# The last normalisation, the token and weight preparation, the ternary layer and the store merged into one unrolled stage

## What was changed

The loads of the raw ternary weights are issued at the start of the sparse attention, into memory that no buffer of that stage uses, and seven of the eight sets of moments are taken by VectorE behind each addition to `X` there. The five blocks that follow become one block, unrolled over the tiles. In it:

- VectorE takes the last moments, normalises two tiles (`EARLY`), rounds them, copies six of the first 16 weight pieces, and then takes the steps of the other six tiles; GpSimd normalises and rounds those six. The normalised tokens are no longer turned in FP32.
- TensorE turns the 16 gate and up pieces through a ring of six banks, the two early tiles among them, then starts the gate and up products. The eight pieces of the down weights are turned one behind each column group of the first two tiles.
- ScalarE makes 18 of the 24 piece copies: ten of the first 16, and all eight of the down weights.
- TensorE's order for tile t is the groups 0, 1, 2 of tile t+1, the turn of tile t, group 3 of tile t+1, the turn of the rounded tokens of tile t+2, and the out product of tile t. ScalarE keeps the same order.
- GpSimd no longer copies the tokens and factors of a tile into buffers for the loop.
- Each tile is stored when its addition is done.

The diff, cut to its core (most removed lines are in the code above):

```diff
-def sparse_attention(nc, g, w):
+def sparse_attention(nc, g, w, loads):
...
     with nc.Block() as block:
+        @block.sync
+        def _(sp):
+            loads(sp)
+
         @block.gpsimd
         def _(pool):
...
                 dve.wait_ge(out_full, t + 1)
                 nc.vector.tensor_tensor(g.X[:, t, :], g.X[:, t, :], out[:, :], ALU.add).then_inc(x_done, 1)
+                if t > 0:
+                    dve.wait_ge(x_done, t)
+                    nc.vector.bn_stats(g.stats[:, t - 1, :], g.X[:, t - 1, :]).then_inc(stats_done, 1)
...
+                         flat.rearrange("(r p) n -> p r n", p=P)).then_inc(g.ternary_loaded[i], 16)
+
+    return loads
...
+PIECES, PIECE = 8, 1024
+FIRST = 2 * PIECES
+RING = 6
+
+
+def copied_by_vector1(k):
+
+
+EARLY = 2
+
+
+def ternary_layer(nc, g, w, out):
...
+    def weight_bank(k):
+
+        return (g.bank[k % RING] if k < FIRST else (out_bank, x_bank)[k % 2])[:, :].bitcast(BF16)
+
...
+    def copied(eng, k):
+
+        by = int(copied_by_vector1(k))
+        eng.wait_ge(weight_copied[by], TERNARY_COPIES[by][k])
+
+    def x_turn_bank(t):
+
+        return (x_bank, out_bank)[t] if t < EARLY else x_bank
+
     with nc.Block() as block:
+        @block.sync
+        def _(sp):
+            rows = out.rearrange("b t d -> (b t) d").rearrange("(n p) d -> p n d", p=P)
+            for t in range(TILES):
+                sp.wait_ge(x_done, t + 1)
+                sp.dma_start(rows[:, t, :], g.X[:, t, :]).then_inc(g.out_stored, 16)
+            sp.wait_ge(g.out_stored, 16 * TILES)
+
+        @block.gpsimd
+        def _(pool):
+            pool.wait_ge(rstd_done, 1)
+            for t in range(EARLY, TILES):
+                nc.gpsimd.tensor_scalar(g.XN[:, t, :], g.X[:, t, :], g.mean_var[:, t, 0:1], g.rstd[:, 2, t:t + 1],
+                                        ALU.subtract, ALU.mult).then_inc(pool_normed, 1)
+            pool.wait_ge(steps_done, 2 * STEPS)
+            for t in range(EARLY, TILES):
+                nc.gpsimd.tensor_scalar(g.XN[:, t, :], g.XN[:, t, :], w.xinv[:, t:t + 1], 127.0, ALU.mult,
+                                        ALU.min).then_inc(pool_scaled, 1)
+                pool.wait_ge(pool_scaled, t - EARLY + 1)
...
         @block.tensor
         def _(pe):
+            def turn_weights(k):
+
                 i, j = k // PIECES, k % PIECES
                 if j == 0:
+                    pe.wait_ge(g.ternary_loaded[i], 16)
+                if k >= FIRST + 2:
+                    copied(pe, k - 2)
+                elif k >= FIRST:
+                    pe.wait_ge(x_copied, EARLY)
+                elif k >= RING:
+                    copied(pe, k - RING)
+                bank = weight_bank(k)
                 for c in range(PIECE // P):
                     at = j * PIECE + c * P
                     last = nc.tensor.transpose(bank[:, c * P:(c + 1) * P], w.raw[i][:, at:at + P], g.ident16[:, :])
...
+            def turn_tokens(t):
+
+                if t < EARLY:
+                    pe.wait_ge(rounded, t + 1)
+                else:
+                    pe.wait_ge(pool_rounded, t - EARLY + 1)
+                    if t == EARLY:
+                        copied(pe, 3 * PIECES - 1)
+                    else:
+                        pe.wait_ge(x_copied, t)
+                bank = x_turn_bank(t)[:, :].bitcast(BF16)
                 for c in range(CH):
...
+            def gate_up(t, r):
+
+                if r == 0:
+                    pe.wait_ge(x_copied, t + 1)
+                if t * R1 + r >= 2:
+                    pe.wait_ge(hidden_done, t * R1 + r - 1)
+                for bank, weight in ((gate[r % 2], w.gateT), (up[r % 2], w.upT)):
+                    for kc in range(CH):
+                        last = nc.tensor.matmul(bank[:, :], w.x16T[:, kc, t * P:(t + 1) * P], weight[:, kc, r * 512:(r + 1) * 512],
+                                                start=kc == 0, stop=kc == CH - 1)
+                last.then_inc(gate_up_full, 1)
+
...
+            def turn_hidden(t):
+
                 pe.wait_ge(h_ready, t + 1)
...
+            for k in range(FIRST):
+                turn_weights(k)
+                if k == FIRST - 3:
+                    for t in range(EARLY):
+                        turn_tokens(t)
+            for k in range(FIRST - RING, FIRST):
+                copied(pe, k)
+            for r in range(R1):
+                gate_up(0, r)
+                turn_weights(FIRST + r)
+            for t in range(TILES):
+                for r in range(R1):
+                    if t < LAST:
+                        gate_up(t + 1, r)
+                    if t == 0:
+                        turn_weights(FIRST + R1 + r)
+                    if r == 2:
+                        turn_hidden(t)
+                if t + EARLY < TILES:
+                    turn_tokens(t + EARLY)
+                out_product(t)
 
...
+            for k in range(FIRST):
+                if not copied_by_vector1(k):
+                    copy_weights(k)
+                if k == FIRST - 2:
+                    for t in range(EARLY):
+                        copy_tokens(t)
+            for r in range(R1):
+                silu(0, r)
+                copy_weights(FIRST + r)
+            for t in range(TILES):
+                for r in range(R1):
+                    if t < LAST:
+                        silu(t + 1, r)
+                    if t == 0:
+                        copy_weights(FIRST + R1 + r)
+                    if r == 2:
+                        copy_hidden(t)
+                if t + EARLY < TILES:
+                    copy_tokens(t + EARLY)
 
...
+            def moments():
+
+                nc.vector.bn_stats(g.stats[:, LAST, :], g.X[:, LAST, :]).then_inc(stats_done, 1)
+                for t in range(TILES):
+                    if t == LAST:
...
+            def token_steps(k):
+
+                lo, hi = ((0, EARLY), (EARLY, TILES))[k]
+                for t in range(lo, hi):
+                    if k == 0:
+                        dve.wait_ge(normed, t + 1)
+                    else:
+                        dve.wait_ge(pool_normed, t - EARLY + 1)
+                    nc.vector.tensor_reduce(w.amax[:, t:t + 1], g.XN[:, t, :], AX.X, ALU.max,
+                                            apply_absolute_value=True).then_inc(amax_done, 1)
...
+            moments()
+            for t in range(EARLY):
+                nc.vector.tensor_scalar(g.XN[:, t, :], g.X[:, t, :], g.mean_var[:, t, 0:1], g.rstd[:, 2, t:t + 1],
+                                        ALU.subtract, ALU.mult).then_inc(normed, 1)
+            token_steps(0)
+            for t in range(EARLY):
+                nc.vector.tensor_scalar(g.XN[:, t, :], g.XN[:, t, :], w.xinv[:, t:t + 1], 127.0, ALU.mult,
+                                        ALU.min).then_inc(scaled, 1)
+            for t in range(EARLY):
+                dve.wait_ge(scaled, t + 1)
+                nc.vector.tensor_scalar(w.x16[:, t, :], g.XN[:, t, :], WHOLE, WHOLE, ALU.add, ALU.subtract).then_inc(rounded, 1)
+            for k in range(FIRST):
+                if copied_by_vector1(k):
+                    dve.wait_ge(weight_turned, k + 1)
+                    nc.vector.tensor_copy(*weight_copy(k)).then_inc(weight_copied[1], 1)
+            token_steps(1)
+            hidden(0)
+            for t in range(TILES):
+                nc.vector.tensor_scalar(w.hmax[:, 3:4], w.hmax[:, 1:2], g.mean[:, 2:3], None, ALU.mult).then_inc(worth_done, 1)
+                if t < LAST:
+                    hidden(t + 1)
+                add_out(t)
 
...
@@ -2448,21 +2541,18 @@
     def ternary_buffers():
         w = Group()
         w.raw = [a(f"f1_raw{i}", [P, INTER1 * CH], BF16, 2) for i in range(3)]
-        after_weights = a.top
-        a.top = a.top - 3 * INTER1 * CH * 2
-        w.x16 = a("f1_x16", [P, TILES, D], BF16, 2)
-        w.x16T = a("f1_x16T", [P, CH, TOK], BF16, 2)
-        w.x = a("f1_x", [P, CH, P], BF16, 2)
+        raw_start, a.top = a.at["f1_raw0"], stage_start
+        w.gateT, w.upT = (a(f"f1_{n}", [P, CH, INTER1], BF16, 2) for n in ("gateT", "upT"))
+        w.downT = a("f1_downT", [P, IC1, D], BF16, 2)
         w.silu, w.h = (a(f"f1_{n}", [P, INTER1], F32) for n in ("silu", "h"))
         w.h16, w.hT = (a(f"f1_{n}", [P, INTER1], BF16, 2) for n in ("h16", "hT"))
         w.y = a("f1_y", [P, D], F32)
-        a.top = after_weights
-        w.gateT, w.upT = (a(f"f1_{n}", [P, CH, INTER1], BF16, 2) for n in ("gateT", "upT"))
-        w.downT = a("f1_downT", [P, IC1, D], BF16, 2)
         w.amax, w.xstep, w.xinv = (a(f"f1_{n}", [P, TILES], F32) for n in ("amax", "xstep", "xinv"))
         w.worth = a("f1_worth", [P, 2, TILES], F32)
-        w.worth_now = a("f1_worth_now", [P, 2, 1], F32)
         w.hmax = a("f1_hmax", [P, 4], F32)
+        assert a.top <= raw_start
+        w.x16 = a.over("f1_x16", [P, TILES, D], BF16, "XNT")
+        w.x16T = a.over("f1_x16T", [P, CH, TOK], BF16, "XNT", TILES * D * 2)
         return w
 
```

(190 more changed lines are left out.)

## What the kernel has to compute

```python
def _layernorm(x, axis=-1, eps=1e-05):
    m = jnp.mean(x, axis=axis, keepdims=True)
    v = jnp.var(x, axis=axis, keepdims=True)
    return (x - m) / jnp.sqrt(v + eps)
...
    def _L1_ffn_ref(x, w_gate, w_up, w_down):
        def _weight_quant(w):
            scale = 1.0 / jnp.clip(jnp.mean(jnp.abs(w)), 1e-05)
            wq = jnp.clip(jnp.round(w * scale), -1.0, 1.0) / scale
            return w + jax.lax.stop_gradient(wq - w)

        def _act_quant(x):
            scale = 127.0 / jnp.clip(jnp.max(jnp.abs(x), axis=-1, keepdims=True), 1e-05)
            xq = jnp.clip(jnp.round(x * scale), -128.0, 127.0) / scale
            return x + jax.lax.stop_gradient(xq - x)

        def _bitlinear(x, w):
            return jnp.einsum('bsi,oi->bso', _act_quant(x), _weight_quant(w))
        gate = jax.nn.silu(_bitlinear(x, w_gate))
        up = _bitlinear(x, w_up)
        return _bitlinear(gate * up, w_down)
...
    x = x + _L0_xattn_ref(...)
    x = x + _L0_attn_ref(...)
    x = x + _L0_ffn_ref(...)
    x = x + _L1_xattn_ref(_layernorm(x, axis=-1), ctx_1024, ctx_1024)
    x = x + _L1_attn_ref(...)
    x = x + _L1_ffn_ref(_layernorm(x, axis=-1), L1_ffn_w_gate, L1_ffn_w_up, L1_ffn_w_down)
    return x
```

## Where the time went without the edit

| quantity | value |
|---|---|
| time, median of 3 runs | 1667.21 us (1666.99 to 1671.73) |
| the profiled execution: its own time | 1663.56 us |
| its span in the trace | 1661.8 us |
| mean granted TensorE clock | 0.953 of full speed |
| busy: TensorE matmul | 1439.6 us (87%) |
| busy: VectorE | 1117.3 us (67%) |
| busy: ScalarE | 621.2 us (37%) |
| busy: GpSimd | 150.9 us (9%) |

### Profiler output for the unedited kernel

The page is one execution under the profiler, slowest core; times in us unless marked ns, Lnnn a source line. Parts: engine busy times, 40 slices in busy tenths (PEclk is TensorE's granted clock), DMA queues, the critical chain, the costliest instruction groups (busy, mean ns, idle before and its releaser), DMA issues. The chain is left out here.

```text
span 1661.8 us, 33522 instructions
## 1 busy us (share of the span) xinstructions
PE 1439.6 (87%) x13860; PEld 949.9 (57%) x13874; DVE 1117.3 (67%) x2291; ACT 621.2 (37%) x1285; POOL 150.9 (9%) x178
## 2 busy tenths in 40 slices
PE   6999999999999986997675999999698977795786
PEld 3677777777777763344645444444355553685342
DVE  5477777777888776604875767756477773757575
ACT  2454455444544522231033110110388871234332
POOL 2300000000000000400020000000000012340000
PEclk9999999999999997999888899999799998897999
DMA  6344434435445334000005000000445511004001
GB/s 243 121 163 141 152 130 166 139 126 182 160 156 166 116 109 133 0 0 3 4 1 209 0 1 0 0 0 0 180 176 208 204 55 45 2 2 152 0 0 51
DMA packets 55333, 153.60 MB, mean 92 GB/s; under 512 B 11885, under 2 KB 16749, under 8 KB 49050
## 3 DMA queue, kind: packets, MB, share of 16 engines
q1 hardware_dynamic: 50074, 134.82, 23.6%
q0 software_dynamic: 5120, 16.78, 2.6%
HBM read 117.73 MB, written 33.85 MB: 91 GB/s over the span
## 5 line engine op out<-in xcount | busy, mean ns | idle before, releaser
L731 ACT ACTIVATE l0x_prob<-l0x_prob,l0x_negmax 128x512 f32<-128x512 f32 x128 | 91.0, 712 | 114.9 <-DVE l0x_negmax L805 114.9
L589 PE MATMUL bank<-l0x_upper_v,l0x_ctxT 128*128 128x512 f32 x256 | 106.1, 414 | 2.0 <-DVE l0x_V L784 2.0
L576 PE MATMUL bank<-l0x_ctxT,l0x_upper_k 128*128 128x512 f32 x256 | 106.7, 417 | 1.3 <-PEq L271 1.3
L1100 DVE CUSTOM_DVE_ANT_0 l1x_prob<-bank,l1x_zeros 128x512 f32<-128x512 f32 x128 | 80.8, 687 | 32.7 <-PE bank L997 32.7
L591 PE MATMUL bank<-l0x_upper_v,l0x_ctxT_lower 128*128 128x512 f32 x256 | 100.9, 394 | 0.0
L578 PE MATMUL bank<-l0x_ctxT,l0x_lower_k 128*128 128x512 f32 x256 | 100.7, 393 | 0.0
L590 PE MATMUL bank<-l0x_lower_v,l0x_ctxT 128*128 128x512 f32 x256 | 100.6, 393 | 0.0
L577 PE MATMUL bank<-l0x_ctxT_lower,l0x_upper_k 128*128 128x512 f32 x256 | 100.2, 391 | 0.0
L1010 PE MATMUL bank<-ident,l1x_prob 128*128 128x128 f32 x512 | 80.7, 286 | 12.9 <-ACT l1x_prob L1063 10.1
L1063 ACT ACTIVATE l1x_prob<-l1x_prob,l1x_negmax 128x512 f32<-128x512 f32 x128 | 91.2, 715 | 0.8 <-DVE l1x_negmax L1100 0.8
L1737 ACT ACTIVATE f_silu<-bank 128x512 f32<-128x512 f32 (+1 forms) x24 | 13.5, 561 | 197.2 <-PE bank L1691 197.2
(11 more groups left out here) (272 smaller groups left out, 3119.1 us busy)
## 6 DMA issues: line engine op xcount, KB each, us to landing
l0x_ctx<-in_ctx SPq DMA_DIRECT2D x16, 1024.0 KB, 5.2
turned_context<-l0x_whole POOLq DMA_DIRECT2D x64, 256.0 KB, 2.4
l1x_KT<-turned_context SPq DMA_DIRECT2D x16, 1024.0 KB, 7.0
l1x_ctx<-in_ctx SPq DMA_DIRECT2D x16, 1024.0 KB, 4.8
fp_weight<-l0x_weight_piece SPq DMA_DIRECT2D x24, 352.0 KB, 4.8
f_raw<-fp_weight SPq DMA_DIRECT2D x3, 2816.0 KB, 17.4
l0x_abs_piece<-in_L_ffn_w_gate SPq DMA_DIRECT2D x16, 512.0 KB, 4.3
l0x_abs_piece<-in_L_ffn_w_up SPq DMA_DIRECT2D x16, 512.0 KB, 5.5
```

Source lines behind the costliest of these rows:

```text
L576: nc.tensor.matmul(bank[:, :], w.upper_k[:, kc, cols], c, start=kc == 0, stop=False)
L589: nc.tensor.matmul(bank[:, :], c, w.upper_v[:, kc, :], start=kc == 0, stop=False)
L731: nc.scalar.activation(w.prob[r][:, :], w.prob[r][:, :], ACT.Exp, scale=-1.0, bias=w.negmax[:, p:p + 1], accum_out=w.rowsum[:, b % 2, p:p ...
L1100: nc.vector.tensor_tensor_reduce(prob(k, r)[:, :], score[r][:, :], w.zeros[:, :], 1.0, 3e38, ALU.add, ALU.min, w.negmax[:, p:p + 1]).then_ ...
```

## Expected

Serial preparation, the ternary layer's TensorE-VectorE loop and the store were taken to bound the kernel's end; 29 - 2.5 - 0.5 - 7.5 + 5 = 23.5 us off 1667.2 gave about 1644 us, range 1635 to 1656.

## On the chip

The kernel now needs 1.4% less time.

The changed kernel takes 1642.92 us, median of 4 runs (1641.65 to 1647.27), against 1667.1 us (1662.24 to 1671.73); the ratio is 0.986 with a 95% interval of 0.9826 to 0.9894. That is 24.2 us less by the medians; the forecast was 23.5.

A forecast was written before the change was run, and what follows sets the result against it.

The forecast's parts named there:

- The preparation gets 29 us shorter: Attention's last addition to first gate product: ten ScalarE piece copies, one 0.5 us token copy, start near 1511.5, 29 us earlier.
- Eight more copies of weight pieces by ScalarE: Behind the first two tiles of the ternary layer, between ScalarE's silus: an estimated 2.5 us lost in all.
- rival: Ternary layer: longer idle halves TensorE's clock in seven periods, late GpSimd holds first tiles 6 us; near 1674; slower 0.03.
- Seven sets of moments in the attention: Sparse attention, where VectorE has idle time: taking seven sets of moments there may cost 0.5 us.
- The turn of one tile between groups 2 and 3 of the next: Ternary layer's loop of TensorE and VectorE: the 1.06 us turn enters it, losing 7.5 us over seven periods.
- The store saves 5 us: Kernel end, 9.5 us after the last addition: only the last tile is left to store, an estimated 5 us saved.

## Afterwards

### Why the prediction was right

The main cause of the gain: the last normalisation, the weight turns and the token rounding, blocks one after the other before, run side by side in one block. The time from the last addition of the attention to the first product of the ternary layer fell from 42.3 to 13.8 us. The lengths of this stretch tell its parts, each from one trace:

| kernel | preparation, us |
|---|---|
| before | 42.3 |
| before, with the weights loaded and the moments taken early | 38.6 |
| changed, with the weights loaded late | 21.7 |
| changed, with all moments taken late | 17.5 |
| changed, with the layer's old order of work | 15.5 |
| changed | 13.8 |

The last two have the same code in this stretch; the granted clock fell to 0.57 for 4 us of one and not in the other. So differences of 1 or 2 us between these lengths mean little.

With both early, merging is worth 38.6 - 13.8 = 24.8 us. That holds more than the overlap: TensorE no longer turns the normalised tokens in FP32, which took it 6.47 us before, and six of the eight tiles and the eight pieces of the down weights are now prepared beside the first products. No run tells these parts from one another.

```profile
1505.92 6.47 PE L250 MATMUL bank<-ident,XN 128*128 128x128 f32 x32 [8.47 <-DVE XN L230]
```

The early loads save nothing in separate blocks, where the weight stage started at a meeting of the engines and not at a load, but 7.9 us in the merged block, which would begin with them. Loads and moments moved early without merging left the time at 0.9995 of before (0.9975 to 1.0015).

Step by step:

- **The preparation gets 29 us shorter, with ScalarE's ten piece copies as the longest chain.** Measured 28.5. ScalarE copied from 1505.68 to 1516.72 nearly without a pause, and TensorE's first product waited for its token copies, so the size was right. (The sum names one token copy of 0.5 us; its start of 1511.5 holds with the two that are made, 1.08 us.) But another path, which the sum left out, ended later still. GpSimd needed 13.44 us to normalise six tiles, and VectorE takes the steps of these tiles ahead of its first product; it began that product at 1520.99, 2.0 us after ScalarE's silu for it was ready. That GpSimd's path was only this little longer is luck.
- **Eight more copies of weight pieces by ScalarE beside the first two tiles cost 2.5 us.** The stretch to group 2 of the third tile (its third group of gate and up columns) grew by 3.5 us, of which one period's growth of 0.67 belongs to the turn below; 2.9 are left. The size held by luck, for its make-up was another. 0.8 us is VectorE's wait for GpSimd: from the first product to group 2 of the first tile 5.42 us passed, against 4.58 before. It was 4.55 and 4.56 in two runs of the changed kernel where the first product came later and VectorE did not wait: one with the old order in the layer, one with the loads issued late. 0.7 us is VectorE's slower work beside GpSimd in the next two tiles (two roundings of 1.51 and not 1.23 us, a scaling of 1.40 and not 1.29). About 1.4 us are left for the turns and copies themselves. The prediction had GpSimd only in its rival, holding the first tiles for 6 us.
- **Seven sets of moments in the attention cost 0.5 us.** The attention did take 1.3 us longer (64.2 to 65.5 us), but with the moments put back it took 66.7, so no run shows that it is they that cost. Putting them back lost 3.7 us of preparation.
- **The turn of one tile between groups 2 and 3 of the next loses 1.06 us in each of seven periods.** Right in kind: with the old order alone put back into the changed kernel the period of one tile fell from 13.54 to 12.65 us, and the time was 0.98 of the kernel before (0.977 to 0.983) where the changed kernel had 0.986 (0.9826 to 0.9894). Wrong in two sizes, besides 7 x 1.06 being 7.4 and not 7.5. The turn costs 0.89 us in the loop, not the 1.06 us that its row shows, since its start overlaps the end of the products ahead of it. And the period to compare with is 12.65 us, not the 12.87 of the hardware loop: unrolled, without the per-tile copies, the same order is 0.2 us faster (which of the two saves it, no run tells). So the period grew by 0.67 us against before, 4.7 us in seven periods and not 7.5.
- **The store saves 5 us.** Measured 6.4: from the last addition to the end 9.5 us before and 3.1 after.
- **The rival: half the clock in every period, and slower than before.** It did not come: the products of the steady periods kept their 1.04 us for four. A lower clock showed at the second tile, as it had before, and newly at the end: the last turn ran behind an idle of 3.4 us at a mean granted clock of 0.58 and took 1.89 us instead of 1.07, and the last stretch took 17.5 us before and 19.3 after. The two other traces with the new order had this idle too, and the last turn and the product behind it took 6.0 to 6.4 us together in all three; they took 4.7 before and with the old order, where the idle was 1.6 and 1.5 us. So this too is a price of the new order. An idle of this length did not always bring it: with the old order 3.13 us of idle in the second tile were followed by a granted clock of 1.00.

By the traces the errors nearly cancel: the attention 0.8 us worse, the preparation 0.5 worse, the store 1.4 better, and the loop with its first and last tiles 8.7 us longer against 10.0 forecast. Inside these 8.7 the terms are further off: 4.7 us for the turn instead of 7.5, 2.9 for the first tiles, and 1.1 for the last turns, which the forecast did not have. So that the time came out within 1 us of the forecast is in part luck.

What stays open: why the attention took 1.3 us longer. It took 64.2 and 64.7 us in the two traces without loads beside it, and 65.5 to 66.7 us in the four with them. The granted clock of its first two stretches of 12 us was 0.61 and 1.00 before and 0.57 and 0.86 after. With the loads alone moved behind it the clock was nearly as after, 0.58 and 0.86, and it took 64.7: some 0.8 us seem to go with the loads. That rests on single traces, and the rest has no cause shown.

### What to carry to other kernels

A chain of short blocks with a meeting of all engines behind each is worth merging where different engines are the limit of each block: look at the sum of the blocks' lengths against the longest single engine's work in them. Moving a load earlier shows its worth only when something would wait for it; here it was worth nothing before the merge and 8 us after it, so single parts of a change cannot be judged one by one in the old order. And when a loop runs through two engines, read the chain of waits for one period before putting any work between its links: 1 us of TensorE work moved to an earlier slot cost 0.89 us a tile, though TensorE had idle time in every period; with it put back the end of the kernel took 7.8 us less, some 6 of them from this. And follow every engine that the next stage waits for, not only the busiest: here the work that was moved to GpSimd ended last.

### What the runs showed of the hardware

GpSimd was far slower at an operation of two steps on one tensor, with scalars per partition or constants, than at a plain subtraction of two tensors. The groups of instructions of the changed kernel on GpSimd, 1504 to 1570 us (busy us, mean ns of one, idle before):

```profile
L2163 POOL TENSOR_SCALAR f_x<-XN 128x512 bf16<-128x512 f32 x6 | 13.5, 2251 | 0.5
L2156 POOL TENSOR_SCALAR XN<-X,mean_var,rstd 128x512 f32<-128x512 f32 x6 | 13.4, 2250 | 18.7 <-DVE rstd L2324 18.7
L2160 POOL TENSOR_SCALAR XN<-XN,f_xinv 128x512 f32<-128x512 f32 x6 | 12.6, 2100 | 1.9 <-DVE f_worth L2343 1.5
```

In the same trace the attention's subtraction of two tensors of this shape took 1.04 us, and VectorE did the normalisation in 3.74/8 = 0.47 us a tile in the kernel before. The Trainium skill's "GPSIMD Engine Reference", section "Engine selection", calls one-input operations roughly line-rate; the trace does not agree: these took about five times as long as VectorE's (2.25 us against 0.47 for the normalisation).

The two engines also slowed each other. VectorE's timeline beside GpSimd's normalisation in the changed kernel:

```profile
1506.04 1.38 DVE L2379 TENSOR_SCALAR XN<-X,mean_var,rstd 128x512 f32<-128x512 f32 x2
...
1508.64 0.60 DVE L2338 TENSOR_SCALAR f_xstep<-f_amax 128x2 f32<-128x2 f32 x1
```

Two tiles took 1.38 us against 0.94 before (two eighths of 3.74), and a tiny operation 0.60 us; the same operation took 0.17 us at 1520.32, while GpSimd was idle. On the other side GpSimd's scaling took 2.60 and not 2.00 us when VectorE worked on 2048 columns beside it (at 1529.28 us), and VectorE's rounding there 1.51 and not 1.23. The Trainium skill's "SBUF — State Buffer", section "SBUF: two separate sides", gives an exclusive lock on the ports that the two share, held for a whole instruction where a VectorE operation uses them; the trace agrees that they interfere, but VectorE's losses of 0.2 to 0.4 us an operation are much less than one of GpSimd's 2.2 us instructions.
